# Decay exponents from one difference with min and max, and a two-operation form of the expert rows' scaling

## The chip, the cores and the metric

The kernel runs on one core of one Trainium2 chip. The metric is device time in microseconds, read as the median of several runs: 476.33 us before the change (three runs, 471.94 to 477.89).

## The reference, cut to what matters

The layer takes x of 32 sequences of 256 tokens with 128 channels, normalizes each token, and computes two things from it: a recurrent block (time mixing with a running, exponentially decayed weighted mean, then channel mixing), and a mixture of experts (one shared expert and, for each token, the best of eight). The output is x + s * silu(g). The change touches the recurrence and the scaling of the experts' input rows.

```python
w = -jnp.exp(time_decay)
def step(carry, kv):                      # over the 256 tokens
    aa, bb, pp = carry
    kk, vv = kv
    ww = u + kk
    p = jnp.maximum(pp, ww)
    e1 = jnp.exp(pp - p); e2 = jnp.exp(ww - p)
    out = (e1 * aa + e2 * vv) / (e1 * bb + e2)
    ww2 = pp + w
    p2 = jnp.maximum(ww2, kk)
    e1b = jnp.exp(ww2 - p2)               # decay of the old state
    e2b = jnp.exp(kk - p2)                # weight of the new value
    return ((e1b * aa + e2b * vv, e1b * bb + e2b, p2), out)
...
score = jax.nn.sigmoid(jnp.max(logits, axis=-1))
xs = x * score[:, None]                   # the rows that the experts read
xe = jnp.where((top_id == e)[:, None], xs, 0.0)
```

## The kernel before, in words

**Tiling.** The 8192 tokens are 16 chunks of 512 (two sequences each), with the 128 channels on the partitions in the recurrent part. Each engine has its own program, and these programs are one fixed list of calls each, written out by hand, chunk by chunk; engines meet only at semaphores. An instruction that waits holds everything behind it in its engine's list.

**The recurrence of a chunk c.** TensorE transposes the normalized tokens into bank BK (`z1_transpose`, L364), ScalarE makes H1 from it (`make_h1`, L948), GpSimd takes the difference D1 of neighbouring tokens (`make_d1`, L1586), VectorE makes the three mixes (`time_mixes`, L2052), and TensorE multiplies the first into the keys, again in BK (`key`, L372). VectorE then runs the running maximum PP over the tokens by two scans (`running_max`, L2060, one for each sequence). `before(PP)` is the maximum up to the token ahead, `now(PP)` that with the present token; V_W holds the decay w, one number for each channel.

**The place of the change on VectorE** is `differences(c)`, L2067 to L2079. It writes four arrays of 128 x 512 with four instructions: E2 = key - now(PP) (L2072), E1 = before(PP) + w - now(PP) (L2073), DD = key - before(PP) (L2077), and DD again with time_first added and cut at 40 (L2079). ScalarE's `decays(c)` (L957 to L965) takes the exponentials of E2, E1 and DD, in this order; the last goes to QQ. The next transpose into BK waits for DD of this chunk (semaphore s_d, L367).

**Behind it** VectorE multiplies E2 with the values (L2084), scans E1 with E2 into BB (`state_b`, L2089) and E1 with EV into AA (`state_a`, L2094), multiplies QQ with the values (L2099), adds both pairs in one instruction (`den_and_num`, L2110); ScalarE makes 1/den by Ln and Exp (L977, L979), VectorE the numerator's gate (`make_tn`, L2115), GpSimd the product RW (`make_rw`, L1606), TensorE the output product (`attention_out`, L398), VectorE the sum X2 and its statistics (`make_x2`, L2118), GpSimd the power -1/2 of its variance (`rstd_of_x2`, L1599), and the channel mixing follows (L421 and L431 on TensorE, L1007 and L1013 on ScalarE).

**The experts.** The tokens' rows are sorted by expert through DRAM: 64 indirect DMAs of GpSimd (`scatter_rows`, L1613), then 71 tiles of 128 rows come back by SyncE's queue (L284), and GpSimd scales each tile in place by the row's score (`scale_rows`, L1617 to L1620, semaphore s_xsc). TensorE transposes the scaled tile (L493), ScalarE copies it (L1044), TensorE multiplies by the gate and up weights (L486), ScalarE takes silu (L1034), VectorE the product HX (L2189), TensorE the down weights (L500), and 71 indirect DMAs of GpSimd (`expert_rows_out`, L1625) send the rows back. GpSimd's list interleaves the scalings, these DMAs, and for each chunk one `make_d1`, one `make_rw` and one `rstd_of_x2`. The last scaling starts 387.6 us after the first instruction; after that GpSimd stores outputs.

Of the kernel before, what the change touches and what calls it, by code (L numbers as in the profile page):

```python
# [5 lines left out]
BATCH, SEQ, CH = 32, 256, 128  # L6
# [42 lines left out]
def program(nc, x, vecs, cst, att_w, f_kw, f_vw, gate_w, sh_up, sh_dn, ex_w, out):  # L49
    f32, i32 = mybir.dt.float32, mybir.dt.int32  # L50
    ALU, ACT, AX = mybir.AluOpType, mybir.ActivationFunctionType, mybir.AxisListType
# [5 lines left out]
    with ctx:  # L57
        def sb(name, width, dt=f32):
            return ctx.enter_context(nc.sbuf_tensor(name, [P, width], dt))

        def sem(name):
            return ctx.enter_context(nc.semaphore(name))

        def bank(name):
            return ctx.enter_context(nc.psum_tensor(name, [P, CHUNK], f32))
# [33 lines left out]
        PP, E1, E2, EV = (sb(n, BPC * (SEQ + 1)) for n in ("pp", "e1", "e2", "ev"))  # L99
# [6 lines left out]
        DD, LQ = sb("dd", CHUNK), sb("lq", CHUNK)  # L106
# [27 lines left out]
        BK, BV = bank("bank_k"), bank("bank_v")  # L134
# [27 lines left out]
        s_pp, s_a, s_b, s_d, s_e1, s_e2 = sem("running_max"), sem("a"), sem("b"), sem("d"), sem("e1"), sem("e2")  # L162
        s_dc, s_q, s_tr = sem("d_clamped"), sem("q"), sem("tanh_r")
# [16 lines left out]
        s_xsc, s_bx, s_xh = sem("xs_scaled"), sem("x_transposed_and_down"), sem("xh_copied")  # L180
# [11 lines left out]
        def vec(n):  # L192
            return VEC[:, n:n + 1]
# [4 lines left out]
        def batches(ap):  # L198
            return ap.rearrange("p (b t) -> p b t", b=BPC)

        def now(t):
            return t[:, :].rearrange("p (b t) -> p b t", b=BPC)[:, :, 1:SEQ + 1]

        def before(t):
            return t[:, :].rearrange("p (b t) -> p b t", b=BPC)[:, :, 0:SEQ]
# [710 lines left out]
        def _(act):  # L916
# [40 lines left out]
            def decays(c):  # L957
                act.wait_ge(s_b, c + 1)
                nc.scalar.activation(now(E2), now(E2), ACT.Exp).then_inc(s_e2, 1)
                act.wait_ge(s_a, c + 1)  # L960
                nc.scalar.activation(now(E1), now(E1), ACT.Exp).then_inc(s_e1, 1)
                act.wait_ge(s_dc, c + 1)
                if c > 0:
                    act.wait_ge(s_num, c)
                nc.scalar.activation(QQ, DD[:, :], ACT.Exp).then_inc(s_q, 1)  # L965
# [111 lines left out]
            nc.scalar.preload_act_table_set("natural_log_exp_and_others")  # L1077
            second_rstd(1)
            decays(0)
            first_xn(8)  # L1080
            first_xt(7)
# [18 lines left out]
            first_xn(13)  # L1100
            nc.scalar.preload_act_table_set("natural_log_exp_and_others")
            decays(1)
            first_xt(13)
            inverse_of_den(0)
# [11 lines left out]
            nc.scalar.preload_act_table_set("natural_log_exp_and_others")  # L1116
            second_rstd(2)
            decays(2)
            nc.scalar.preload_act_table_set("silu_and_others")
            shared_part(6, 1)  # L1120
# [445 lines left out]
        def _(pool):  # L1566
# [50 lines left out]
            def scale_rows(n):  # L1617
                pool.wait_ge(s_xs[n % NXS], 16 * (n // NXS + 1))
                xs = XS[n % NXS]
                nc.gpsimd.tensor_scalar(xs[:, 0:CH], xs[:, 0:CH], xs[:, CH + 1:CH + 2], None, ALU.mult).then_inc(s_xsc, 1)  # L1620

            def expert_rows_out(n):
                pool.wait_ge(s_xh, n + 3)
# [106 lines left out]
            make_d1(4)  # L1730
            scatter_rows(63)
            scale_rows(0)
            make_rw(3)
            scale_rows(1)
            scale_rows(2)
            rstd_of_x2(2)
            make_d1(5)
# [189 lines left out]
        def _(dve):  # L1927
# [139 lines left out]
            def differences(c):  # L2067
                dve.wait_ge(s_pp, 2 * c + 2)
                if c > 0:
                    dve.wait_ge(s_aa, c)  # L2070
                    dve.wait_ge(s_bb, c)
                nc.vector.tensor_tensor(now(E2), batches(BK[:, :]), now(PP), ALU.subtract).then_inc(s_b, 1)  # L2072
                nc.vector.scalar_tensor_tensor(now(E1), before(PP), vec(V_W), now(PP), ALU.add, ALU.subtract)\  # L2073
                  .then_inc(s_a, 1)
                if c > 0:
                    dve.wait_ge(s_q, c)
                nc.vector.tensor_tensor(batches(DD[:, :]), batches(BK[:, :]), before(PP), ALU.subtract).then_inc(s_d, 1)  # L2077
                dve.wait_ge(s_d, c + 1)
                nc.vector.tensor_scalar(DD[:, :], DD[:, :], vec(V_FIRST), DMAX, ALU.add, ALU.min).then_inc(s_dc, 1)  # L2079

            def weighted_values(c):
# [172 lines left out]
            first_bias(7)  # L2254
            keep_logits(4)
            differences(0)
            first_aggregate(8)
            first_stats(9)
# [40 lines left out]
            first_bias(14)  # L2299
            keep_logits(10)  # L2300
            differences(1)
            first_aggregate(15)
            keep_logits(11)
# [17 lines left out]
            running_max(2)  # L2321
            make_z1(3)
            differences(2)
            keep_logits(14)
            make_x2(0)
# [376 lines left out]
```

## Time and profile before

| | |
|---|---|
| median of 3 runs | 476.33 us (471.94 to 477.89) |
| profiled execution: span from first to last instruction | 482.7 us |
| mean granted TensorE clock of it | 0.965 |
| busy: TensorE, VectorE, ScalarE, GpSimd | 435.8, 405.1, 344.8, 312.6 us |
| DMA moved | 61.30 MB, 127 GB/s in the mean |

No other time than its span is shown for the profiled execution. The profile names engines PE (TensorE matmul), PEld (its weight load, which runs beside PE), DVE (VectorE), ACT (ScalarE), POOL (GpSimd) and SPq (SyncE's DMA queue). A row of a group gives the line of the kernel, the engine, the operation, the tiles written and read, how often it ran, its busy time with the mean of one in ns, and the idle time of the engine just before it with what ended that. Busy time of PE is partly modelled, so a busy PE is no proof of PE at its peak.

### The profile page before, as it was taken

The page shows a single profiled execution, that of the slowest core. Times are in us where ns is not written, and L with a number is a line of the kernel's source. Part 1 is how long each engine was busy: PE and PEld are TensorE (multiplying, and loading weights), DVE is VectorE, ACT ScalarE, POOL GpSimd, SP SyncE. Part 2 cuts the span into 40 slices and gives each one's busy share as a digit, 9 for nine tenths or more (in the row PEclk, how much of TensorE's full clock was granted, in tenths as well). Part 3 has the DMA queues.
Part 4 walks back from the last instruction along what each step waited for, and adds up shares of the span by engine and source line. Part 5 has one row for each costly group of instructions (what it writes and reads, how often), then busy time and mean ns, then how long its engine had stood idle before and what let it go on. Part 6 is the DMA issues. An engine that isn't in the chain of part 4 may idle for free. (4 is left out here: it accounts for less than half of the span.)

```text
span 482.7 us, 9423 instructions
## 1 busy us (share of the span) xinstructions
PE 435.8 (90%) x2635; PEld 328.2 (68%) x2635; DVE 405.1 (84%) x905; ACT 344.8 (71%) x669; POOL 312.6 (65%) x300
## 2 busy tenths in 40 slices
PE   2998889966897999989999999998899999789995
PEld 1665666633464778687977878786779695547673
DVE  4798977946996899999998887989987999988474
ACT  4687756624676959877896969785877887965743
POOL 6326887572888668748778677769586976337230
PEclk9998966997999999999999999999999999989998
DMA  8221671110361156335445553546545560689632
GB/s 242 67 79 55 176 295 40 35 45 17 88 202 41 51 141 201 110 115 158 143 145 169 174 152 116 176 134 189 152 142 172 168 175 19 161 175 186 67 37 73
DMA packets 55202, 61.30 MB, mean 127 GB/s; under 512 B 5920, under 2 KB 43297, under 8 KB 55088
## 3 DMA queue, kind: packets, MB, share of 16 engines
q1 hardware_dynamic: 43536, 48.71, 34.5%
q0 software_dynamic: 11184, 11.94, 11.2%
q8 instruction: 21, 0.34, 0.3%
q14 instruction: 29, 0.24, 0.2%
q10 hardware_dynamic: 432, 0.08, 0.1%
HBM read 46.97 MB, written 17.59 MB: 134 GB/s over the span
## 5 line engine op out<-in xcount | busy, mean ns | idle before, releaser
L1625 POOL DMA_INDIRECT routed_out<-xh,xs x71 | 86.2, 1214 | 24.2 <-issue 15.2
L486 PEld LDWEIGHTS bank_ring<-xh,ew 128*128 128x128 f32 x568 | 70.6, 192 | 16.9 <-issue 14.4
L1613 POOL DMA_INDIRECT tokens_by_expert<-xn,pos x64 | 67.7, 1058 | 19.6 <-issue 17.3
L486 PE MATMUL bank_ring<-xh,ew 128*128 128x128 f32 x568 | 75.8, 276 | 3.5 <-DVE hx L2189 3.4
L431 PEld LDWEIGHTS bank_out<-fvw,kk 128*128 128x128 f32 x512 | 62.2, 192 | 10.7 <-issue 10.2
L431 PE MATMUL bank_out<-fvw,kk 128*128 128x128 f32 x512 | 64.6, 275 | 0.6 <-ACT kk L1013 0.6
L1620 POOL TENSOR_SCALAR xs<-xs 128x128 f32<-128x128 f32 x71 | 60.0, 850 | 6.8 <-DMA xs<-tokens_by_expert 5.2
L500 PE MATMUL bank_ring<-ew,hx 128*128 128x128 f32 x284 | 43.3, 275 | 0.0
L1044 ACT ACTIVATE xh<-bank_ring 128x256 f32<-128x256 f32 (+1 forms) x75 | 27.6, 368 | 17.5 <-PE bank_ring L500 11.2
L1013 ACT ACTIVATE kk<-rk 128x512 f32<-128x512 f32 x64 | 39.3, 625 | 0.4
L500 PEld LDWEIGHTS bank_ring<-ew,hx 128*128 128x128 f32 x284 | 37.6, 192 | 1.0 <-issue 0.5
L1599 POOL TENSOR_TENSOR x_sm<-x_sm,minus_half 128x4 f32<-128x4 f32 x16 | 19.6, 1227 | 27.7 <-DVE x_sm L2135 27.5
L986 ACT ACTIVATE z<-x,x_sm 128x128 f32<-128x128 f32 x64 | 26.3, 483 | 11.8 <-DVE x_sm L2140 10.2
L2189 DVE TENSOR_TENSOR hx<-px,bank_ring 128x256 f32<-128x256 f32 x71 | 28.6, 411 | 6.8 <-ACT px L1034 5.8
L421 PE MATMUL bank_fa<-xk,fkw 128*128 128x512 f32 x64 | 33.6, 607 | 0.8 <-DVE xk L2151 0.8
L421 PE MATMUL bank_fb<-xk,fkw 128*128 128x512 f32 x64 | 33.6, 607 | 0.1
L1637 POOL DMA_DIRECT2D out<-xn x13 | 17.1, 1509 | 24.0 <-DVE xn L2207 17.8
L1590 POOL TENSOR_TENSOR d<-h 128x512 f32<-128x512 f32 x16 | 17.7, 1106 | 22.4 <-ACT h L954 22.3
L1034 ACT ACTIVATE px<-bank_ring 128x256 f32<-128x256 f32 x71 | 26.5, 381 | 7.3 <-PE bank_ring L486 6.5
L470 PE MATMUL bank_ring<-xt,sup 128*128 128x512 f32 x44 | 26.9, 699 | 5.2 <-ACT tg L1023 3.1
L925 ACT ACTIVATE xn<-xi,nb,rs 128x128 f32<-128x128 f32 x64 | 26.2, 484 | 5.3 <-DVE nb L1948 5.3
L441 PEld LDWEIGHTS bank_ring<-sdn,hs 128*128 128x128 f32 x176 | 22.1, 200 | 10.1 <-DVE hs L2170 7.2
(181 smaller groups left out, 1080.3 us busy)
## 6 DMA issues: line engine op xcount, KB each, us to landing
ew<-ex_w SPq DMA_DIRECT2D x71, 384.0 KB
xi<-x SPq DMA_DIRECT2D x19, 256.0 KB, 2.9
xs<-tokens_by_expert SPq DMA_DIRECT2D x71, 66.0 KB
ew<-routed_out SPq DMA_DIRECT2D x16, 256.0 KB, 3.3
out<-x SPq DMA_DIRECT2D x2, 1664.0 KB
out<-xn POOLq DMA_DIRECT2D x13, 256.0 KB, 6.2
routed_out<-xh,xs POOLq DMA_INDIRECT x71
tokens_by_expert<-xn,pos POOLq DMA_INDIRECT x64
```

The source lines that it names most:

```text
L421: nc.tensor.matmul((FA, FB)[q % 2][:, :], part(FKW, q, P), XK2[:, :], start=True, stop=True)\
L431: last = nc.tensor.matmul(part(BO, j, CH), KK[:, q * CHUNK + j * P:q * CHUNK + (j + 1) * P], part(FVW, q, CH), start=(q + j == 0), stop=(q ...
L470: nc.tensor.matmul(ring(5 * m + 3 * q + 1)[:, :], part(SUP, EQ + q, P), part(XT, m, CHUNK), start=True, stop=True).then_inc(s_su, 1)
L486: last = nc.tensor.matmul(part(GU[n % 2], q, P), part(w, q, P), xt[:, 0:P], start=True, stop=True)
L500: last = nc.tensor.matmul(BX[:, P:P + CH], part(h, q, P), part(w, 2 * EQ + q, CH), start=(q == 0), stop=(q == EQ - 1))
L1013: nc.scalar.activation(part(KK, q, CHUNK), part(RK, q % 2, CHUNK), ACT.Square).then_inc(s_kk, 1)
L1034: nc.scalar.activation(PX[n % 2][:, :], GU[n % 2][:, 0:EF], ACT.Silu).then_inc(s_px, 1)
L1044: nc.scalar.activation(XH[n % NXH][:, a:b], BX[:, a:b], ACT.Copy).then_inc(s_xh, 1)
L1613: nc.gpsimd.indirect_dma_start(xs_dram, bass.IndirectOffsetOnAxis(ap=POS[:, t:t + 1], axis=0), XN[:, t * XROW:(t + 1) * XROW], None).then_ ...
L1620: nc.gpsimd.tensor_scalar(xs[:, 0:CH], xs[:, 0:CH], xs[:, CH + 1:CH + 2], None, ALU.mult).then_inc(s_xsc, 1)
L1625: nc.gpsimd.indirect_dma_start(routed_dram, bass.IndirectOffsetOnAxis(ap=XS[(n - 2) % NXS][:, CH:CH + 1].bitcast(i32), axis=0), XH[n % NXH ...
L2189: nc.vector.tensor_tensor(HX[n % NHX][:, :], PX[n % 2][:, :], GU[n % 2][:, EF:2 * EF], ALU.mult)\
```

## The change: what it does

With w the decay, the three exponents are all functions of D = key - before(PP). As now(PP) = max(before(PP) + w, key), E2 = min(D - w, 0) and E1 = -max(D - w, 0). The new `differences` makes D first, by the old instruction, and then E2, E1 and the clamped DD from it, each with one `tensor_scalar`; E1 is made with the opposite sign, which ScalarE turns by `scale=-1.0` in the exponential. The wait for the previous chunk's QQ moves ahead of the first instruction, those for the previous AA and BB go behind it. On GpSimd the scaling's `tensor_scalar`, which had one multiplication and no second operation, gets a second one, by 1.0.

```diff
@@ decays (ScalarE)
-                nc.scalar.activation(now(E1), now(E1), ACT.Exp).then_inc(s_e1, 1)
+                nc.scalar.activation(now(E1), now(E1), ACT.Exp, scale=-1.0).then_inc(s_e1, 1)
@@ scale_rows (GpSimd)
-                nc.gpsimd.tensor_scalar(xs[:, 0:CH], xs[:, 0:CH], xs[:, CH + 1:CH + 2], None, ALU.mult).then_inc(s_xsc, 1)
+                nc.gpsimd.tensor_scalar(xs[:, 0:CH], xs[:, 0:CH], xs[:, CH + 1:CH + 2], 1.0, ALU.mult, ALU.mult)\
+                  .then_inc(s_xsc, 1)
@@ differences (VectorE)
                 dve.wait_ge(s_pp, 2 * c + 2)
                 if c > 0:
+                    dve.wait_ge(s_q, c)
+                nc.vector.tensor_tensor(batches(DD[:, :]), batches(BK[:, :]), before(PP), ALU.subtract).then_inc(s_d, 1)
+                if c > 0:
                     dve.wait_ge(s_aa, c)
                     dve.wait_ge(s_bb, c)
-                nc.vector.tensor_tensor(now(E2), batches(BK[:, :]), now(PP), ALU.subtract).then_inc(s_b, 1)
-                nc.vector.scalar_tensor_tensor(now(E1), before(PP), vec(V_W), now(PP), ALU.add, ALU.subtract)\
-                  .then_inc(s_a, 1)
-                if c > 0:
-                    dve.wait_ge(s_q, c)
-                nc.vector.tensor_tensor(batches(DD[:, :]), batches(BK[:, :]), before(PP), ALU.subtract).then_inc(s_d, 1)
                 dve.wait_ge(s_d, c + 1)
+                nc.vector.tensor_scalar(now(E2), batches(DD[:, :]), vec(V_W), 0.0, ALU.subtract, ALU.min).then_inc(s_b, 1)
+                nc.vector.tensor_scalar(now(E1), batches(DD[:, :]), vec(V_W), 0.0, ALU.subtract, ALU.max).then_inc(s_a, 1)
                 nc.vector.tensor_scalar(DD[:, :], DD[:, :], vec(V_FIRST), DMAX, ALU.add, ALU.min).then_inc(s_dc, 1)
```

## Rows read from the trace of the kernel before

**Rows 1.** Busy time by stage: us, PE, PEld, DVE, ACT, POOL, granted clock, DMA, GB/s.

```profile
20.00:62.00 42.00, 37.59 (x214) 26.27 (x212) 38.98 (x161) 31.11 (x68) 24.60 (x23) 0.96 0.36 104
62.00:80.00 18.00, 15.99 (x46) 11.07 (x47) 14.58 (x44) 10.96 (x19) 14.12 (x15) 0.53 0.52 194
120.00:160.00 40.00, 35.17 (x173) 21.87 (x172) 34.21 (x55) 29.53 (x47) 31.01 (x27) 1.00 0.32 101
...
160.00:388.00 228.00, 221.55 (x1544) 182.35 (x1544) 206.81 (x384) 179.74 (x363) 171.01 (x164) 1.00 0.50 149
```

**Rows 2.** Waits of PE from 160 to 388 us: in total, times, longest.

```profile
PE bank_ring L486 <- DVE hx L2189: 3.0, 4, 1.2
PE bank_k L369 <- DVE z L2049: 1.0, 1, 1.0
PE bank_fa L421 <- DVE xk L2151: 0.8, 2, 0.6
PE bank_ring L493 <- POOL xs L1620: 0.7, 1, 0.7
```

**Rows 3.** Groups of VectorE with shapes apart: busy us, mean ns.

```profile
L2073 DVE SCALAR_TENSOR_TENSOR e<-pp,vectors 128x512 f32<-128x512 f32 x16 | 12.2, 760 | 0.0
L2072 DVE TENSOR_TENSOR e<-bank_k,pp 128x512 f32<-128x512 f32 x16 | 11.0, 687 | 0.2
L2077 DVE TENSOR_TENSOR dd<-bank_k,pp 128x512 f32<-128x512 f32 x16 | 10.9, 682 | 0.0
L2079 DVE TENSOR_SCALAR dd<-dd,vectors 128x512 f32<-128x512 f32 x16 | 9.5, 591 | 0.6
```

**Rows 4.** Single lines: ns of one, smallest, median and largest, then first and last start.

```profile
L2079 DVE TENSOR_SCALAR dd<-dd,vectors x16: 485/488/1858, 34.6 to 409.9; 128x512 f32<-128x512 f32 x16
L1620 POOL TENSOR_SCALAR xs<-xs x71: 594/778/2031, 161.2 to 387.6; 128x128 f32<-128x128 f32 x71
```

**Rows 5.** Order of time, one late chunk: start us, length us, what.

```profile
290.87 0.69 DVE L2072 TENSOR_TENSOR e<-bank_k,pp 128x512 f32<-128x512 f32 x1
291.48 0.74 DVE L2073 SCALAR_TENSOR_TENSOR e<-pp,vectors 128x512 f32<-128x512 f32 x1
292.14 0.69 DVE L2077 TENSOR_TENSOR dd<-bank_k,pp 128x512 f32<-128x512 f32 x1
292.86 0.49 DVE L2079 TENSOR_SCALAR dd<-dd,vectors 128x512 f32<-128x512 f32 x1
293.57 0.63 ACT L959 ACTIVATE e<-e 128x512 f32<-128x512 f32 x1
```

**Rows 6.** The same of chunk 1, where ScalarE waited for it.

```profile
69.96 0.69 DVE L2072 TENSOR_TENSOR e<-bank_k,pp 128x512 f32<-128x512 f32 x1
...
70.69 0.63 ACT L959 ACTIVATE e<-e 128x512 f32<-128x512 f32 x1 [0.62 <-DVE e L2072]
...
72.64 0.63 ACT L965 ACTIVATE q_and_q_value<-dd 128x512 f32<-128x512 f32 x1 [0.66 <-issue]
```

**Rows 7.** Groups of ScalarE: two exponentials, without and with a scale.

```profile
L979 ACT ACTIVATE lq<-lq 128x512 f32<-128x512 f32 x16 | 10.1, 631 | 0.5
...
L961 ACT ACTIVATE e<-e 128x512 f32<-128x512 f32 x16 | 9.9, 618 | 0.1
```

**Rows 8.** Groups of GpSimd: the scaling, a small cast, the shortest fills.

```profile
L1620 POOL TENSOR_SCALAR xs<-xs 128x128 f32<-128x128 f32 x71 | 60.0, 850 | 6.8 <-DMA xs<-tokens_by_expert 5.2
...
L1580 POOL CAST xn<-consts 128x64 int32<-128x64 f32 x1 | 0.3, 297 | 0.0
...
L2695 POOL MEMSET const-float32-1.0<- 128x1 f32 x1 | 0.1, 98 | 0.0
```

**Rows 9.** Waits of GpSimd from 160 to 388 us.

```profile
POOL x_sm L1599 <- DVE x_sm L2135: 17.7, 9, 4.4
POOL routed_out L1625 <- issue: 13.2, 59, 0.6
POOL d L1590 <- ACT h L954: 8.3, 5, 3.9
```

**Rows 10.** Waits of other engines for GpSimd, whole span.

```profile
DVE xk L2057 <- POOL d L1590: 3.8, 4, 1.9
...
DVE den_num L2110 <- POOL rw L1606: 1.2, 1, 1.2
DVE x_sm L2140 <- POOL x_sm L1599: 1.2, 3, 0.7
```

## The prediction, made before the changed kernel was run

> **What bounds the kernel now.** I read the busy time by stage first, then who waits for whom, then the single lines that change. The stages show a kernel without one plain bound before 160 us (PE 37.59 of 42 us and DVE 38.98 between 20 and 62; 35.17 and 34.21 of 40 between 120 and 160), and TensorE as the bound behind it: between 160 and 388 us, where the experts run, PE is busy 221.55 of 228 us at a granted clock of 1.00, DVE 206.81, POOL 171.01 [rows 1]. What a faster VectorE or GpSimd can give in that long stage is thus at most PE's idle time, 228 - 221.55 = 6.5 us. The waits say whose it is: 3.0 + 1.0 + 0.8 = 4.8 us for VectorE's results and 0.7 us for a scaled row tile [rows 2]. In the last 90 us nothing of the change runs, but for the last chunk's differences at 408 us, of which the last instruction starts at 409.9 [rows 4].
>
> **VectorE: two instructions replaced, the order turned.** For each of 16 chunks L2072 (median near its mean of 687 ns) and L2073 (760 ns) go, L2077 and L2079 stay [rows 3], and two `tensor_scalar` come, 128 x 512 in fp32 from SBUF to SBUF with a per-partition scalar and an immediate. That is the form of L2079, whose median is 488 ns [rows 4]; the new ones differ in the operations, which I cost at nothing, and in writing two runs of 256 with a gap of one element. The bounds for one: L2079's smallest, 485 ns, and the full rate of a two-input instruction of this size, 682 ns of L2077, should the gap cost it the fast form. I take 488: the output of two equal runs halves as evenly as L2079's, and L2079 is the nearest row by operation, size and memory.
>
> Lengths overlap at their ends, so I check by starts. In one chunk the four start at 290.87, 291.48, 292.14 and 292.86, and the last is 0.49 long: 2.48 us in all [rows 5]. L2072 costs 0.61 and L2073 0.66 of it; L2077, behind which L2079 waits for its result, costs 0.72. After: 0.72 for DD, then two of 0.49 less the 0.08 by which L2072 too is overlapped, 0.41 each, then 0.49: 2.03 us. The saving is 0.45 us for a chunk, 16 x 0.45 = 7.2 us. Here is the case with no disturbance.
>
> The disturbance is in the same rows: L2079's mean is 591 against a median of 488, with one of 1858 ns [rows 3, 4]. Charged in the mean, 103 ns for each of 32 new instructions, it takes 3.3 us; L2073's own, about 760 - 740 = 20 ns, goes with it and gives back 0.3. So VectorE saves 7.2 - 3.3 + 0.3 = 4.2 us by means and 7.2 by medians. The one outlier makes up most of the mean, so I take a middle, 5.5 us of 405.1, or 0.34 us a chunk.
>
> The Trainium skill, "SBUF — State Buffer", section "Who interferes with whom", has a rule that speaks against this edit: a VectorE instruction in a two-port mode and one of GpSimd lock each other out, and the one that came second waits to the end; `tensor_scalar` can enter that mode. By this rule the change triples such instructions, and removes only one that reads two SBUF inputs, which the rule also lists for GpSimd's reads. The sum would be the 4.2 us by that rule, 7.2 without it. The outlier of 1858 ns agrees with it; the median of 488 says that in 15 of 16 cases or nearly it did not bite on VectorE's side.
>
> **Who gets results earlier or later.** E2 is ready 0.72 + 0.49 = 1.21 us after the start instead of 0.69, E1 after 1.62 instead of 1.35, the clamped DD after 2.03 instead of 2.48. In the late chunk ScalarE's first exponential starts 293.57 - 290.87 = 2.70 us after L2072, so nothing is late [rows 5]. In chunk 1 it waited for E2 [rows 6], and a second early chunk is alike; there the first exponential is 0.5 us later, but the third, started by ScalarE at 72.64, 2.68 us after L2072, needs only DD and the two exponentials ahead, which end by then all the same. I cost this at 0; if ScalarE's cover were gone it would be 2 x 0.5 = 1 us. The exponential with `scale=-1.0` is like L979's (631 ns) against L961's 618 [rows 7]: 16 x 0.013 = 0.2 us of ScalarE, hidden, it is not the bound.
>
> **Waits and queues.** The wait for the previous QQ moves ahead by two instructions, and AA, BB of the previous chunk are made earlier in VectorE's own list. The previous chunk's exponentials lie some 20 us back, so no wait is added and nothing behind it on VectorE is held. BK is released 1.3 us earlier for the next transpose, but PE waited at L369 for z, not for that [rows 2]: 0. No DMA is added or moved, and no instruction on any engine, so the code that must be fetched has the same length.
>
> **What the saved VectorE time is worth.** Before 160 us there are five chunks' differences (32.6 to 158.8 us), 5 x 0.34 = 1.7 us of VectorE. It and PE are both busy for 85 to 93% and hand work back and forth, so I give half: 0.9 us. After it 11 chunks, 3.7 us of VectorE, against 4.8 us of PE waits for VectorE, which fall in only seven places [rows 2]; a saving is kept only where such a wait is next. I give a third: 1.2 us. Sum: 2.1 us.
>
> **GpSimd: the second multiplication.** The trace has no `tensor_scalar` of GpSimd with two operations, so it is bounded. One-operation scalings take 594 ns at least, 778 in the median, 850 in the mean, 60.0 us in all [rows 4, 8]. From above: 594 less the shortest fixed part seen, 98 ns, is 496 ns of element work, and a second pass of it in full gives 1090, +71 x 0.50 = +35 us. From below: another code path might be quicker; a cast of 64 elements takes 297 ns [rows 8], so with twice the elements hardly under 300, -71 x 0.3 = -21 us. Between them I take no change, as the nearest row is the scaling itself, and the end within 44 us of cover: GpSimd is idle 228 - 171.01 = 57 us in the stage, of which 13.2 is issue between its DMAs and the rest waits for data [rows 1, 9]. So a change of 100 or 200 ns either way, 7 to 14 us, moves the end by a microsecond at most: PE waited for a scaled tile once, 0.7 us [rows 2]. What holds the other queues is small too: 3.8 + 1.2 + 1.2 us [rows 10].
>
> **The sum.** The span of 482.7 us is 6.4 above the median of the runs; nothing in the sum scales with that gap, so I carry the difference over: 482.7 - 2.1 = 480.6 for the span, 476.3 - 2.1 = 474.2 us for the median.
>
> **The rivals.**
> *The GpSimd scaling gets clearly faster* and the VectorE saving comes without disturbance. For it: 594 ns for 128 elements in a row is long beside 297 for 64 with a large step. Then GpSimd has 20 us more slack, the powers and products of the chunks come earlier, and PE gets most of its 6.5 us back plus 2 us before 160: 476.3 - 8 = 468 us. Against it: GpSimd's waits show it early, not late.
>
> *The second multiplication is paid in full* (the slower side). Place: L1620 in GpSimd's list. Price: 35 us in the stage, 3.5 us for each of 10 chunks; the cover is 44 / 10 = 4.4 us a chunk but uneven, the longest single wait being 4.4 [rows 9]. Behind a late scaling stand the rows out, RW and the power of X2, and PE's products wait for these. With a third unhidden, 12 us, less 2 of VectorE: 486 us. It decides from about 250 ns more for each scaling, where the chunks with little cover lose. Below that it is hidden.
>
> *The ports take the gain back*: new `tensor_scalar` wait for GpSimd or hold it. If each of the 32 lost 0.23 us more than now, VectorE's 7.2 us would be gone: 476 to 478 us. For it the one case of 1858 ns; against it 15 others. The skill's rule named above leads here.
>
> *The text's saving doesn't appear at all* (the gapped output runs at 682 ns): then 2 x 0.6 us replace 1.27, and the time is 476.
>
> **How the numbers follow.** Forecast 0.50 (471 to 477 by its own range); scaling faster 0.22 at 468; ports or gap take it back 0.18 at 476 to 478; second multiplication in full 0.10 at 486. There is one more spread that no case changes: the granted clock is 0.53 between 62 and 80 us [rows 1], and 18 x 0.47 = 8.5 us more or less would come with that stretch; the timed runs differ by 6 us. The range to hold 8 in 10 is 467 to 480.5. A change over 2%, 9.5 us, is about what a measurement tells from none: below 466.8 I need the fast rival beyond its price or a shorter stretch of low clock, 0.13; above 485.9 the slow rival, 0.06; within, 0.81.
>
> **What would show it.** Right: L2077 first, then three `tensor_scalar` of about 490 ns, starts 0.41 apart; VectorE's busy time down by 4 to 7 us; PE still above 96% from 160 to 388. Wrong: new instructions at 680 ns, or several above 1 us beside a GpSimd one; a scaling whose smallest is not near 594; PE waiting for the scaled tile, or for Z2 behind the power on GpSimd, by many microseconds; a low clock at other places than before.

## The result, and the profile after

The changed kernel takes 468.59 us in the median of 20 runs (465.64 to 472.26), the kernel before, timed again beside it, 472.04 us in 20 (469.5 to 477.89). The ratio is 0.9937 with a 95% interval of 0.9916 to 0.9958: a small gain of about 3.0 us, within the 2% and clear of noise. The forecast was a gain of 2.1 us, and its number, 474.2 us, lies 5.6 us too high: 4.3 us of that is the level it started from, and the rest is a gain that came out larger. What failed in the mechanism is where the gain comes from: the forecast gave it all to VectorE and put GpSimd's scaling at nothing. In a few timed runs the core is in a slower state; they are left out of all ratios and of the pooled medians below.

The page of the changed kernel gives the span and each engine's busy time with its share and the number of instructions:

```profile
span 466.5 us, 9438 instructions
PE 429.6 (92%) x2635; PEld 325.4 (70%) x2635; DVE 392.6 (84%) x905; ACT 344.0 (74%) x669; POOL 298.7 (64%) x300
```

VectorE has 12.5 us less than in the first profile (8.7 less than in the second profile of the kernel before, read below), GpSimd 13.9 us less. The kernel before has 9423 instructions, so 15 were added where the forecast had none: they are waits of VectorE ahead of E2, and `order_only`, below, with as many added, costs nothing that can be seen. The groups of VectorE in `differences`, with shapes apart (busy us, mean ns, idle before), answer to [rows 3]:

```profile
L2072 DVE TENSOR_TENSOR dd<-bank_k,pp 128x512 f32<-128x512 f32 x16 | 11.0, 685 | 0.2
...
L2077 DVE TENSOR_SCALAR e<-dd,vectors 128x512 f32<-128x512 f32 x16 | 8.4, 524 | 2.1
L2079 DVE TENSOR_SCALAR dd<-dd,vectors 128x512 f32<-128x512 f32 x16 | 8.3, 520 | 0.0
L2078 DVE TENSOR_SCALAR e<-dd,vectors 128x512 f32<-128x512 f32 x16 | 8.3, 519 | 0.0
```

The single lines (ns: smallest, median, largest; first and last start) answer to [rows 4]:

```profile
L2077 DVE TENSOR_SCALAR e<-dd,vectors x16: 487/490/752, 32.5 to 393.9; 128x512 f32<-128x512 f32 x16
L1620 POOL TENSOR_SCALAR xs<-xs x71: 361/509/1824, 151.2 to 373.4; 128x128 f32<-128x128 f32 x71
```

The new instruction on VectorE is as forecast: 490 ns, the gap in what it writes costs nothing. The scaling on GpSimd is not: its smallest falls from 594 to 361 ns, its median from 778 to 509. The second multiplication does not cost; the instruction is quicker with it. `scale_forms`, below, tests this form beside the old one.

One late chunk in the order of time, to be laid beside [rows 5]:

```profile
278.88 0.69 DVE L2072 TENSOR_TENSOR dd<-bank_k,pp 128x512 f32<-128x512 f32 x1
279.70 0.49 DVE L2077 TENSOR_SCALAR e<-dd,vectors 128x512 f32<-128x512 f32 x1
280.11 0.61 DVE L2078 TENSOR_SCALAR e<-dd,vectors 128x512 f32<-128x512 f32 x1
280.63 0.47 DVE L2079 TENSOR_SCALAR dd<-dd,vectors 128x512 f32<-128x512 f32 x1
281.58 0.63 ACT L959 ACTIVATE e<-e 128x512 f32<-128x512 f32 x1
```

The four now take 281.10 - 278.88 = 2.22 us, against 2.48 before and 2.03 forecast. E2 starts 0.82 after DD, not 0.72, and one of the three was stretched to 0.61. ScalarE starts its first exponential 2.70 us after the first instruction, exactly as before.

**Where the time went.** The expert stage, from the first transpose of a scaled tile (L493) to the last weight load of the down product (L500), runs at a granted clock of 1.00 in every profile, and in the three kernels that were profiled twice after the change its length repeats to 0.1 us, so it is the best ruler here. It is not exact: for the kernel before, the two profiles differ by 1.4 us in it. Busy time by stage: us, PE, PEld, DVE, ACT, POOL, granted clock, DMA, GB/s. First the changed kernel, with the stretch ahead of the stage, the stage, and the stretch behind it:

```profile
0.00:152.90 152.90, 129.85 (x650) 86.76 (x651) 122.04 (x385) 103.64 (x196) 104.46 (x109) 0.93 0.35 111
152.90:390.90 238.00, 233.99 (x1645) 194.19 (x1644) 214.04 (x413) 191.36 (x386) 167.81 (x172) 1.00 0.52 151
390.90:466.50 75.60, 65.71 (x346) 44.44 (x344) 56.47 (x109) 49.04 (x87) 26.46 (x20) 0.95 0.64 112
```

Then the kernel before in the execution read for the forecast:

```profile
0.00:163.00 163.00, 134.44 (x649) 89.38 (x650) 127.14 (x385) 104.42 (x196) 104.17 (x109) 0.92 0.33 104
163.00:405.70 242.70, 235.66 (x1645) 193.99 (x1644) 221.26 (x414) 191.30 (x386) 181.93 (x172) 1.00 0.50 148
```

The two spans differ by 16.2 us, five times the gain in the runs. The stage gives 242.70 - 238.00 = 4.7 of them, the stretch ahead of it 10.1. The kernel before was therefore profiled once more, below, and there the stretch ahead is 151.60 us: those 10.1 us belong to the execution, not to the change.

### The profile page after: what moved, and what is told of

It reads as the page before. It is cut to its first block and busy times, and to the rows that moved or that the text cites. A ratio compares the mean times of both kernels' runs of the same rounds, so it can differ in the third digit from the quotient of the medians.

```text
span 466.5 us, 9438 instructions
## 1 busy us (share of the span) xinstructions
PE 429.6 (92%) x2635; PEld 325.4 (70%) x2635; DVE 392.6 (84%) x905; ACT 344.0 (74%) x669; POOL 298.7 (64%) x300
## 5 line engine op out<-in xcount | busy, mean ns | idle before, releaser
L1626 POOL DMA_INDIRECT routed_out<-xh,xs x71 | 87.5, 1232 | 26.3 <-issue 14.3
L1613 POOL DMA_INDIRECT tokens_by_expert<-xn,pos x64 | 69.0, 1078 | 19.7 <-issue 17.4
L486 PEld LDWEIGHTS bank_ring<-xh,ew 128*128 128x128 f32 x568 | 70.8, 192 | 13.8 <-issue 11.4
L1620 POOL TENSOR_SCALAR xs<-xs 128x128 f32<-128x128 f32 x71 | 43.5, 617 | 8.6 <-DMA xs<-tokens_by_expert 7.1
L500 PE MATMUL bank_ring<-ew,hx 128*128 128x128 f32 x284 | 43.4, 275 | 0.0
L500 PEld LDWEIGHTS bank_ring<-ew,hx 128*128 128x128 f32 x284 | 37.6, 192 | 1.1 <-issue 0.5
L1638 POOL DMA_DIRECT2D out<-xn x13 | 17.0, 1506 | 22.6 <-DVE xn L2207 16.5
L1606 POOL TENSOR_TENSOR rw<-den_num,lq 128x512 f32<-128x512 f32 x16 | 21.8, 1365 | 12.5 <-PE bank_fb L398 5.7
L470 PE MATMUL bank_ring<-xt,sup 128*128 128x512 f32 x44 | 25.2, 658 | 4.3 <-DVE hs L2170 4.2
L464 PE MATMUL bank_ring<-xt,sup 128*128 128x512 f32 x44 | 27.2, 704 | 1.2 <-ACT tg L1023 1.1
```

What stands on the lines that cost most here:

```text
L464: nc.tensor.matmul(ring(5 * m + 3 * q)[:, :], part(SUP, q, P), part(XT, m, CHUNK), start=True, stop=True)\
L486: last = nc.tensor.matmul(part(GU[n % 2], q, P), part(w, q, P), xt[:, 0:P], start=True, stop=True)
L500: last = nc.tensor.matmul(BX[:, P:P + CH], part(h, q, P), part(w, 2 * EQ + q, CH), start=(q == 0), stop=(q == EQ - 1))
L1613: nc.gpsimd.indirect_dma_start(xs_dram, bass.IndirectOffsetOnAxis(ap=POS[:, t:t + 1], axis=0), XN[:, t * XROW:(t + 1) * XROW], None).then_ ...
L1626: nc.gpsimd.indirect_dma_start(routed_dram, bass.IndirectOffsetOnAxis(ap=XS[(n - 2) % NXS][:, CH:CH + 1].bitcast(i32), axis=0), XH[n % NXH ...
```

## The experiments

Ratios are to the kernel before, with their 95% intervals, 12 runs each where timed. Theories V, G and S and the others are named in the expectations, which stand as they were written before the runs.

### The two halves and the kernel before

`dve_only` is the changed kernel with the scaling put back (its signal to s_xsc stays and is not shown):

```diff
-                nc.gpsimd.tensor_scalar(xs[:, 0:CH], xs[:, 0:CH], xs[:, CH + 1:CH + 2], 1.0, ALU.mult, ALU.mult)
+                nc.gpsimd.tensor_scalar(xs[:, 0:CH], xs[:, 0:CH], xs[:, CH + 1:CH + 2], None, ALU.mult)
```

> Only the differences on VectorE are changed, the scaling on GpSimd stays in its one-operation form. Theory V (the time comes from VectorE, as forecast): ratio to before 0.994 to 0.996, the scaling's median near 778 ns and its smallest 594 ns, three tensor_scalar near 490 ns for each chunk, VectorE's busy time down by about 5 us. Theory G (the quicker scaling on GpSimd makes the gain): ratio 0.998 to 1.002, though VectorE's rows change in the same way. Theory S (both count and add): ratio 0.996 to 0.998.

Measured: 470.61 us, 0.9984 (0.9953 to 1.0015).

`pool_only` is the kernel before with the opposite edit of that line alone.

> Only the scaling on GpSimd is changed, VectorE's differences are those of before. Theory V: ratio 0.999 to 1.001, since TensorE waited for a scaled tile only once in the trace of before. Theory G: ratio 0.992 to 0.995. Theory S: 0.996 to 0.998. In each the scaling's smallest is 361 ns and its median near 510 ns, about 16 us of GpSimd less than before.

Measured: 470.96 us, 0.9997 (0.9955 to 1.0038). `before_again` has no edit.

> The kernel before itself, timed and profiled again beside the others. All theories: ratio 0.998 to 1.002. Its profile should have a span near 470 us (the timed runs lie 1.9 us above their spans), 12 us under the one first read; the stretches that were longer there than now are then chance of one execution (low granted clock between 62 and 80 us, idle VectorE between 105 and 112 us), and not the change.

Measured: 471.94 us, 0.9991 (0.9946 to 1.0037), span 470.1 us. The expected stage rows of this second profile:

```profile
0.00:151.60 151.60, 127.24 (x650) 85.34 (x651) 124.90 (x385) 104.01 (x196) 105.42 (x109) 0.95 0.35 112
151.60:392.90 241.30, 235.39 (x1645) 194.10 (x1644) 219.75 (x413) 191.21 (x386) 182.19 (x172) 1.00 0.48 149
392.90:470.10 77.20, 65.88 (x346) 44.81 (x344) 56.63 (x109) 49.03 (x87) 26.47 (x20) 0.96 0.60 109
```

The same program, 12.6 us shorter, and 11.4 of them ahead of the stage. With this profile as the base the stage gives 241.3 - 238.0 = 3.3 us to the change, about what the runs show. That the base is 241.3 and not the 242.7 of the first profile has one more witness: `order_only`, below, does the old work in another order, and its stage is 241.2.

No theory fits both ratios: VectorE's half lies in the range of G, above those of V and S, and GpSimd's half in the range of V. Each interval reaches into S, and both hold 1. Together the halves gave less than the whole, 0.9984 x 0.9997 = 0.9981 against 0.9937, so all three were run once more, beside a dose.

`both_again` is the changed kernel unchanged, `dve_only_2` and `pool_only_2` the halves.

> The changed kernel again, beside its two halves in the same rounds. So far the halves alone gave 0.9984 (0.9953 to 1.0015) and 0.9997 (0.9955 to 1.0038), both together 0.9937 (0.9916 to 0.9958): more than their product, 0.9981. Theory C (the halves help each other, since each alone leaves the other engine late): ratio here 0.993 to 0.995 and clearly below the product of the two halves measured beside it. Theory N (the gap is noise of the halves' runs): the halves come out lower than before and their product within 0.002 of this.

> VectorE's half alone, again. Theory C: ratio 0.998 to 1.000. Theory N: 0.995 to 0.997.

> GpSimd's half alone, again. Theory C: ratio 0.998 to 1.000. Theory N: 0.996 to 0.998.

Measured: 468.23 us, 0.9927 (0.9899 to 0.9955); 469.47 us, 0.9973 (0.9949 to 0.9998); 469.54 us, 0.9978 (0.9944 to 1.0012). The halves came out lower than before, as theory N said (the gap was noise), and their product is now 0.9951. It still lies 0.0024 above the whole, a little more than N's 0.002, but the intervals are wide enough for that; of the four intervals of the halves only that of `dve_only_2` leaves 1 out. By the median over the runs of both rounds (24, 21 and 32), 470.07, 469.70 and 468.57 against 471.27 of before in the second, the halves save 1.2 and 1.6 us and the whole 2.7. The sum is 2.8, so by these medians both count and add, which is theory S. Theory C, in which they help each other much, has no support in them, but the timed runs alone do not decide it.

The stage shows the same with far less spread. VectorE's half, twice:

```profile
150.80:391.30 240.50, 235.05 (x1644) 194.13 (x1642) 214.90 (x413) 191.67 (x386) 182.68 (x172) 1.00 0.48 149
```

```profile
150.60:391.20 240.60, 235.20 (x1645) 194.22 (x1643) 215.31 (x413) 191.67 (x386) 182.41 (x172) 1.00 0.51 149
```

GpSimd's half, twice:

```profile
150.30:389.80 239.50, 234.51 (x1644) 194.12 (x1643) 218.35 (x414) 191.14 (x386) 168.19 (x172) 1.00 0.49 150
```

```profile
151.50:390.90 239.40, 234.44 (x1645) 194.08 (x1644) 218.23 (x413) 191.14 (x386) 167.70 (x172) 1.00 0.52 150
```

And both edits, the second profile of the changed kernel:

```profile
0.00:151.60 151.60, 129.36 (x649) 86.02 (x650) 123.84 (x385) 103.71 (x196) 105.09 (x109) 0.94 0.35 112
151.60:389.60 238.00, 233.97 (x1645) 194.19 (x1644) 214.03 (x414) 191.49 (x386) 168.77 (x172) 1.00 0.52 151
389.60:466.80 77.20, 65.94 (x346) 44.28 (x344) 56.52 (x109) 49.06 (x87) 26.42 (x20) 0.97 0.62 109
```

What is to be read here: stage lengths of 241.3, 240.5 and 240.6, 239.5 and 239.4, 238.0 and 238.0. VectorE's half takes 0.75 us off the stage, GpSimd's 1.85, both together 3.3. That GpSimd's half gives 1.1 us more than VectorE's does not depend on the 241.3; these three amounts do. Outside the stage this profile and `before_again` are equal to the tenth, 151.6 and 77.2 us, so in this pair all of the gain lies in the stage. It is one pair: the stretch behind the stage is 75.6 us in three profiles with VectorE's edit (`after`, `dve_only`, `scale_forms`), 78.4 in a fourth (`dve_only_2`) and 76.9 to 77.2 in the five of kernels without it, and a small gain there is not excluded. Each edit also gives more when the other is there: VectorE's 1.45 instead of 0.75, GpSimd's 2.55 instead of 1.85. That is a trace of theory C, 0.7 us, too small for the timed runs, and it hangs on the 241.3: with the 242.7 of the first profile as the base it would be -0.7.

### What a microsecond of each engine is worth

`dve_dose`: the changed kernel with one old instruction in front. As it writes E2, the waits for the previous AA and BB stand ahead of it, and so ahead of DD, again.

```diff
...
+                nc.vector.tensor_tensor(now(E2), batches(BK[:, :]), now(PP), ALU.subtract)
                 nc.vector.tensor_tensor(batches(DD[:, :]), batches(BK[:, :]), before(PP), ALU.subtract).then_inc(s_d, 1)
```

> The changed kernel with the old subtraction into E2 put back in front of each chunk's difference; its result is written over. That is 0.6 us more of VectorE for a chunk, 9.7 us in all, more than the change had saved. If VectorE's time is worth what the forecast gave it (2.1 of 5.5 us, 0.38), the time rises by about 3.7 us over the changed kernel, to a ratio of 1.001 to 1.003 to before; if it is worth nothing (TensorE alone bounds), it stays at 0.994; if it lies on the path in full, 9.7 us, 1.014.

Measured: 472.83 us, 1.0010 (0.9977 to 1.0043), 4.6 us over the 468.23 of the changed kernel beside it. The stage:

```profile
153.90:394.10 240.20, 234.90 (x1644) 194.33 (x1643) 220.33 (x424) 191.39 (x386) 167.40 (x172) 1.00 0.52 150
```

VectorE has 6.3 us more in the stage, and the stage is 2.2 us longer: 0.35 for each us, which is the third that the forecast gave. Over the whole kernel it is 4.6 us for 9.7, 0.47, or 3.9 us by the two ratios; either way near the 0.38 that the expectation took from the forecast, and neither nothing nor all.

`pool_dose` adds an instruction of GpSimd behind each scaling that reads and writes SBUF, `pool_dose_write` two fills in the same place. Each waits for the dose before it.

```diff
+                if n > 0:
+                    pool.wait_ge(s_dose, n)
+                nc.gpsimd.tensor_scalar(PAD[:, 0:CH], NH[:, 0:1].to_broadcast([P, CH]), 1.0, 1.0, ALU.mult, ALU.mult)\
+                  .then_inc(s_dose, 1)
```

```diff
+                if n > 0:
+                    pool.wait_ge(s_dose, 2 * n)
+                nc.gpsimd.memset(PAD[:, 0:XROW // 2], 0.0).then_inc(s_dose, 1)
+                nc.gpsimd.memset(PAD[:, XROW // 2:XROW], 0.0).then_inc(s_dose, 1)
```

> The changed kernel with one more tensor_scalar of 128 columns on GpSimd behind each scaling, reading and writing SBUF, its result used by nobody: about 0.36 us alone, 71 times, 26 us of GpSimd in the expert stage. Theory Q (GpSimd's time in its list is worth something, as the half on GpSimd alone suggests: 2.1 us for 16.5): 26 us cost 3 to 4 us or more, since the cover shrinks, ratio to before 0.999 to 1.004. Theory H (hidden, as forecast): the time of the changed kernel, 0.992 to 0.995.

> The same place, but two fills of 66 columns, which only write SBUF: about 0.31 us, 22 us in all. Theory Q1 (it is the place in GpSimd's list that costs): about 0.85 of what the reading dose costs. Theory Q2 (it is the meeting with VectorE at SBUF's read side that costs, VectorE's busy time fell by 2.8 us when only GpSimd's scaling was changed): at most a third of it, and VectorE's busy time stays near 393 us, while the reading dose raises it by 3 us or more.

Measured: 470.89 us, 0.9989 (0.9952 to 1.0026), and 469.87 us, 0.9977 (0.9935 to 1.0019). The stages, the reading dose first:

```profile
151.60:392.20 240.60, 235.19 (x1644) 193.97 (x1643) 215.66 (x414) 191.88 (x386) 190.28 (x242) 1.00 0.50 149
```

```profile
150.70:391.00 240.30, 234.87 (x1644) 193.95 (x1643) 216.81 (x412) 191.56 (x386) 178.80 (x312) 1.00 0.50 150
```

22 us more of GpSimd cost 2.6 us of the stage, and 10.5 us by fills cost 2.3. Theory H, hidden, is refuted by the stage, and Q is upheld, though the 2.6 us are less than the 3 to 4 that it gave for 26. The fills, which only write, cost 0.88 of the reading dose. They raise VectorE's busy time no less (216.81 against 214.03) than the reading dose does (215.66), so Q2, the meeting at SBUF's read side, is out. Q1, the place in GpSimd's list, gave 0.85, but that it fits is partly luck: it counted on fills of 22 us, and they took 10.5, as the second of a pair begins 0.09 us after the first, which takes 0.14. By the time taken, their price is nearly twice that of the reading dose. So the reading is not what costs, and whether it is the place in the list alone or also a meeting with VectorE of another kind, these two runs leave open. Against much of the second speaks `order_only`, below: its VectorE is as little busy in the stage (217.96 us) as with the quick scaling (218.35 and 218.23), and its stage is as long as before. By the timed medians the fills cost 1.3 us and the reading dose 2.3; there the intervals overlap too much to tell them apart.

### The order alone

`order_only` is the kernel before with DD computed first and the old two instructions behind it; the next transpose into BK waits for E2 too.

```diff
+                    pe.wait_ge(s_b, c)
...
+                    dve.wait_ge(s_q, c)
+                nc.vector.tensor_tensor(batches(DD[:, :]), batches(BK[:, :]), before(PP), ALU.subtract).then_inc(s_d, 1)
...
                 nc.vector.tensor_tensor(now(E2), batches(BK[:, :]), now(PP), ALU.subtract).then_inc(s_b, 1)
                 nc.vector.scalar_tensor_tensor(now(E1), before(PP), vec(V_W), now(PP), ALU.add, ALU.subtract)\
                   .then_inc(s_a, 1)
...
-                nc.vector.tensor_tensor(batches(DD[:, :]), batches(BK[:, :]), before(PP), ALU.subtract).then_inc(s_d, 1)
```

> The kernel before with the difference DD computed first and then E2, E1 by the old two instructions, so that only the order and the waits are those of the change. The forecast costs this at 0: ratio 0.998 to 1.002. The rival that the order itself helps or harms: E2 is 0.7 us later and E1 0.7 us later than before for each chunk; if these were on the path before 160 us, +2 to +3 us, ratio 1.004 to 1.006.

Measured: 472.55 us, 0.9993 (0.9957 to 1.0029). The stage:

```profile
153.20:394.40 241.20, 235.31 (x1644) 194.00 (x1643) 217.96 (x413) 191.58 (x386) 181.87 (x172) 1.00 0.50 149
```

With 241.2 us against the 241.3 of `before_again`, the order is worth nothing that can be seen, as forecast. Its VectorE has 1.8 us less busy time there than in `before_again`, for the same work: so much of that figure is chance of one execution.

### Which form of the scaling is quick

`scale_forms` gives each tile one of four forms in turn; L1622, L1624, L1626 and L1628 of its text, each put on one line here and without its signal to s_xsc:

```diff
+                if n % 4 == 0:   nc.gpsimd.tensor_scalar(row, row, score, None, ALU.mult)
+                elif n % 4 == 1: nc.gpsimd.tensor_scalar(row, row, score, 1.0, ALU.mult, ALU.mult)
+                elif n % 4 == 2: nc.gpsimd.tensor_scalar(row, row, score, 0.0, ALU.mult, ALU.add)
+                else:            nc.gpsimd.tensor_scalar(row, row, 1.0, score, ALU.mult, ALU.mult)
```

> The changed kernel with four forms of the scaling in turn by tile number: one multiplication and no second operation; two multiplications, score then 1.0; multiplication by the score, then 0.0 added; two multiplications, 1.0 then the score. Theory P (a second operation as such takes the quick path, whatever it is): smallest 594 ns for the first form and 361 ns for the three others. Theory M (only two like operations are quick): 361 ns for the two forms with two multiplications, 594 ns or more for multiply and add. Theory O (the first operand's kind matters): the form with 1.0 first differs from the one with the score first.

Measured: one run of 467.43 us. The single lines of its profile:

```profile
L1622 POOL TENSOR_SCALAR xs<-xs x18: 605/877/1218, 150.0 to 368.4; 128x128 f32<-128x128 f32 x18
L1624 POOL TENSOR_SCALAR xs<-xs x18: 362/384/1412, 152.2 to 369.3; 128x128 f32<-128x128 f32 x18
L1626 POOL TENSOR_SCALAR xs<-xs x18: 363/452/1797, 152.6 to 372.5; 128x128 f32<-128x128 f32 x18
L1628 POOL TENSOR_SCALAR xs<-xs x17: 364/602/1857, 155.4 to 363.2; 128x128 f32<-128x128 f32 x17
```

The smallest values are the instruction undisturbed: 605 ns without a second operation, 362 to 364 with any. Theory P holds; M and O fall. The medians scatter, and why is not shown. The stage of this kernel:

```profile
151.80:389.90 238.10, 234.14 (x1644) 194.31 (x1643) 214.14 (x413) 191.33 (x386) 171.82 (x172) 1.00 0.48 151
```

A quarter of the tiles in the old form puts 3 to 4 us back on GpSimd and costs, in this one profile, 0.1 us of the stage. Small amounts seem to cost next to nothing, so the prices above need not hold for them.

### A use of GpSimd's new slack that failed

`sums_on_pool` moves eight final sums from VectorE to GpSimd (chunks 3 to 10): in its list one stands ahead of the first store, five in a row behind it, and one behind each of the next two stores.

```diff
+                nc.gpsimd.tensor_tensor(part(XT, m, CHUNK), part(XT, m, CHUNK), RR[m % 4], ALU.add).then_inc(s_fd, 1)
...
-            final_sum(3)
...
+            dve.wait_ge(s_fd, EARLY)
             final_sum(11)
```

> The changed kernel with eight of the final sums (shared plus routed output, chunks 3 to 10) moved from VectorE to GpSimd, which is idle for over half of the stretch from 388 to 420 us. VectorE loses 8 x 0.6 = 4.8 us where it is 96% busy; GpSimd gets about 8 x 1.1. At the price that the dose on VectorE showed, 0.47 us of the end for each us, it would be 2.2 us faster than the changed kernel, ratio 0.988 to 0.990. If the sums come later on GpSimd than VectorE's list gave them, the silu and stores behind them wait and the gain is gone or turned: 0.993 to 0.998.

Measured: 474.85 us, 1.0070 (1.0041 to 1.0100): slower than the kernel before, and outside of both expectations. Its stage, 238.0 us, is that of the changed kernel; the loss lies behind it. The order of time there shows where (start us, length us), VectorE's instructions and then GpSimd's five sums, merged:

```profile
403.92 0.69 DVE L2177 SCALAR_TENSOR_TENSOR xn<-xi,x 128x512 f32<-128x512 f32 x1
404.53 8.39 DVE L2109 TENSOR_TENSOR_SCAN bb_aa<-e,ev 128x514 f32<-128x514 f32 x1
412.84 0.66 DVE L2196 TENSOR_TENSOR hs<-tg,bank_ring 128x512 f32<-128x512 f32 x1
...
405.16 6.66 POOL L1636 TENSOR_TENSOR xt<-xt,ew 128x512 f32<-128x512 f32 x5
```

The scan of AA (L2109 in this text), elsewhere 1.22 us long, lasts 8.39 us: from 0.6 us before GpSimd's five sums until 1.1 us after their end. Everything behind it on VectorE is 7.2 us late, and TensorE waited once for about as long, for the HS that VectorE makes next:

```profile
PE bank_ring L454 <- DVE hs L2196: 7.6, 1, 7.6
```

The Trainium skill, "SBUF — State Buffer", section "Who interferes with whom", says that a VectorE instruction with two SBUF inputs contends with a GpSimd instruction that reads SBUF. By that rule, the trace agrees: the scan reads E1 and EV from SBUF, the sums read two SBUF inputs. It lost not to one of them but to all five in a row, though by the record it began first. It happened once, in the one profile of this kernel.

## Why the prediction was right or wrong, point by point

**The level: wrong.** The forecast subtracted 2.1 us from 476.33, the median of three runs. Twenty runs of the same kernel have a median of 472.04, and the first profile, read as typical, was 12.6 us longer than the second. The ratio forecast, 474.2 / 476.33 = 0.9955, lies within the measured interval of 0.9916 to 0.9958; that it does is luck in good part, since the forecast left out what GpSimd gives and counted 0.9 us ahead of the experts that no profile shows. The number in microseconds does not stand beside the 468.59 measured. The warning was in the text of the forecast itself: a span 6.4 us above the median, with low clock from 62 to 80 us [rows 1]; the offset was carried over instead of being taken as a sign that neither was typical.

**VectorE's instructions: right in length, the disturbance ascribed wrongly.** 490 ns each instead of 488, no cost of the gap. The saving for a chunk without disturbance was forecast at 0.45 us; E2 begins 0.10 later behind DD than L2079 did, which leaves 0.35. The disturbance was charged to the wrong thing. The forecast took most of its 3.3 us from the one case of 1858 ns on L2079 [rows 4], as if each new instruction would bring its share of such cases. In the changed kernel's first profile there is none, and the three lines' means lie 34 to 40 ns over their medians instead of 103; in its second there is one again, and in the second profile of the kernel before there is one on L2073, an old instruction with two inputs in SBUF that the change removes:

```profile
L2077 DVE TENSOR_SCALAR e<-dd,vectors x16: 487/490/1749, 32.9 to 392.7; 128x512 f32<-128x512 f32 x16
L2073 DVE SCALAR_TENSOR_TENSOR e<-pp,vectors x16: 732/742/2229, 32.4 to 395.7; 128x512 f32<-128x512 f32 x16
```

Three times as many of the short instructions do not bring more long cases: over all profiles the lines of `differences` have one of over 1 us or none, with the change and without. The stage, which holds ten chunks' differences, shows 219.75 - 215.1 = 4.6 us less of VectorE's busy time with VectorE's half alone, or 2.9 if `order_only` is the base: 0.29 to 0.46 a chunk, where the forecast had 0.34. So the rival of the ports, for which the forecast also named a rule of the Trainium skill, did not come true for these short instructions; a long wait of that kind showed in `sums_on_pool`.

**What VectorE's time is worth: right in the stage, not seen before it.** A third, 1.2 us, was forecast for the stage; the dose gives 0.35 for each us. The edit itself gives 0.75 us without the quick scaling, which is 0.16 for each of 4.6 us, and 1.45 with it, 0.34 for each. The 0.9 us forecast ahead of the experts isn't there: that stretch is 151.6 us long in `before_again` and in `both_again`, and from 150.3 to 153.9 over all profiles after the first, which is more than the effect sought. It stays open.

**Order, waits and ScalarE: right**, by `order_only`, by the unchanged 2.70 us to the first exponential in the late chunk, and by chunk 1 of the changed kernel: there the first exponential starts 1.34 us after the first subtraction (69.42 - 68.08), 0.61 later than in [rows 6], but the third 2.39 us after it (70.47 - 68.08), not later than the 2.68 before.

**GpSimd's scaling: the step that failed.** The forecast took no change in its length, "as the nearest row is the scaling itself", and held 100 or 200 ns either way to be hidden, a microsecond at most. Both were off. The instruction loses 233 ns of its smallest time and as much of its mean (850 to 617), 16.5 us in all; and this is worth 1.85 us of the stage alone and 2.55 beside VectorE's edit, more than the part of VectorE. The argument from cover, 44 us of GpSimd waiting for data [rows 9], fails in this: those waits stand in front of some instructions of GpSimd's list, and others have no cover at all. Which ones, `before_again` shows. The power of X2 is not held by the scalings: it waited for its input 10 times out of 11 in the stage.

```profile
POOL x_sm L1599 <- DVE x_sm L2135: 17.0, 10, 2.5
```

The difference D1 and the product RW are held by what stands ahead of them in the list: in six of the stage's 11 chunks D1 starts 0.5 to 3.0 us after H1, its input, is there, RW in some up to 3.6 us after its. Here is D1 in one chunk (start us, length us), with two scalings between its input and itself, in `before_again` and in `pool_only`:

```profile
226.43 0.77 ACT L954 ACTIVATE h<-bank_k,vectors 128x512 f32<-128x512 f32 x1
228.47 1.75 POOL L1620 TENSOR_SCALAR xs<-xs 128x128 f32<-128x128 f32 x2
230.15 1.07 POOL L1590 TENSOR_TENSOR d<-h 128x512 f32<-128x512 f32 x1
```

```profile
224.45 0.77 ACT L954 ACTIVATE h<-bank_k,vectors 128x512 f32<-128x512 f32 x1
226.43 1.27 POOL L1620 TENSOR_SCALAR xs<-xs 128x128 f32<-128x128 f32 x2
227.63 1.06 POOL L1590 TENSOR_TENSOR d<-h 128x512 f32<-128x512 f32 x1
```

The quick scaling takes this from 2.95 to 2.41 us, and three others of the six down by 0.2 to 0.4 us. That is a way by which the time reaches TensorE; that all of the 1.85 us goes by it is not shown. TensorE's own direct waits for GpSimd hardly showed it: 0.7 us for a scaled tile before [rows 2], 0.5 after.

```profile
PE bank_ring L486 <- DVE hx L2189: 1.4, 2, 1.0
PE bank_k L369 <- DVE z L2050: 1.0, 1, 1.0
PE bank_ring L493 <- POOL xs L1620: 0.5, 1, 0.5
```

These are TensorE's waits in the stage of the changed kernel. The wait that fell most is the one for HX, which VectorE makes: 2.2 us in `before_again`, 2.0 in `pool_only`, 1.4 here.

```profile
PE bank_ring L486 <- DVE hx L2189: 2.2, 4, 1.2
```

A wait names who came last, not whose slack would have helped.

**The rival of the quick scaling** had the mechanism: it named 594 ns as long beside a cast and its floor of 300 ns is near the 361 measured. It was given 0.22, and its price of 8 us for both edits was over twice the 3.0 us measured, as it gave TensorE nearly all of its idle time back and 2 us more ahead of the experts. That its time, 468 us, lies 0.6 us from the one measured is luck: the level was too high by 4.3 us and the gain too large by 5. Of the 5.9 us of that idle time in `before_again` (241.30 - 235.39), 4.0 remain (238.00 - 233.97). The rest of the 3.3 us is PE's own busy time, 1.4 us less for the same instructions. As that time is partly modelled, it probably had waits in it, which is not shown. So the cap of 6.5 us, idle time alone, was not a cap in principle.

**The slower rival** has the sign wrong for the instruction, but the doses bear it out in kind: time added to GpSimd's list is not free. The price is smaller, 2.6 us for 22 (0.12 for each), where the rival took a third.

## What to carry to other kernels

Where several engines are each over 70% busy and run fixed lists, price a microsecond on each of them by a dose in the same place, instead of asking whether the engine has idle time: here one us is worth 0.16 to 0.35 on VectorE and, from 10 us up, 0.12 to 0.22 on GpSimd. Before reading a trace as the kernel, read a second execution of the same kernel, and use the stretch whose length repeats (here the expert stage, to 0.1 us in three kernels, but 1.4 us apart in a fourth) as the ruler for small changes. Work moved to GpSimd can stop a VectorE instruction that reads two SBUF arrays for as long as a row of it goes on, as it did once here, so an idle engine is not yet a free one.

## What the runs showed of the hardware that was not expected

- GpSimd's `tensor_scalar` on 128 x 128 fp32 takes 592 to 605 ns with one operation and 361 to 364 ns with any second one, be it a multiplication by 1.0 or an addition of 0.0, in either order of the operands.
- A VectorE scan with two SBUF inputs of 1.22 us lasted 8.39 us beside five consecutive GpSimd additions that read SBUF.
- Fills on GpSimd, which only write, in the place of a reading instruction lengthened the stage nearly as much (2.3 against 2.6 us) with half of the busy time (10.5 against 22 us). Why is open.
